# Axial attention: reduced maxima turned earlier in pair 0, weight squares moved, eps added on GpSimd, warm-up matmuls and an extra output buffer at the end

**Profile.** How to read it: one execution, slowest core, us unless ns; L and a number is a source line. 1 busy time by engine, 2 the same in 40 slices (tenths; PEclk the granted TensorE clock), 3 DMA queues, 4 the chain that set the end, 5 groups by cost and what they waited for, 6 DMA issues and landing times.

```text
span 300.9 us, 10723 instructions
## 1 busy us (share of the span) xinstructions
PE 271.1 (90%) x4200; PEld 224.6 (75%) x4200; DVE 247.2 (82%) x544; ACT 193.1 (64%) x288; POOL 197.4 (66%) x178
## 2 busy tenths in 40 slices
PE   2597697699999999999999999999999999999774
PEld 2476475478887878887878787878787888888653
DVE  1398784858899989999999999999999977777684
ACT  0101346675969697878787878787878887866220
POOL 8103384899896969696969696969696856350000
PEclk9997999999999999999999999999999999999799
DMA  5980000007476668575757576766666666676001
GB/s 154 302 198 0 1 2 2 2 13 182 108 169 152 158 161 186 128 173 140 172 142 169 144 166 147 165 149 161 153 159 155 158 160 161 159 168 150 17 20 54
DMA packets 34601, 38.84 MB, mean 129 GB/s; under 512 B 4880, under 2 KB 21904, under 8 KB 34576
## 3 DMA queue, kind: packets, MB, share of 16 engines
q1 hardware_dynamic: 33168, 37.77, 52.8%
q10 hardware_dynamic: 1408, 0.72, 0.8%
HBM read 4.92 MB, written 4.19 MB: 30 GB/s over the span
## 4 chain that ended last, share of the span: by engine, by line
PE 45%; DVE 17%; issue 10%; POOL 8%; SPq 7%; DMA 6%; ACT 5%; ACTq 0%; DVEq 0%; POOLq 0%
PE work_b L921 8%; PE work_a L921 7%; SPq L276 7%; PE score_ps L987 6%; PE sum_ps L1017 6%; PE attn_ps L1032 5%; DVE row_max L707 5%; PE sum_ps L1044 4%; DMA x_sb<-in_x 4%; POOL qk_part L385 3%; ACT probs L488 2%; PE score_ps L1003 2%; DVE ch_stats L651 2%; PE work_a L908 2%; DMA stack<-qk_part 2%
## 5 line engine op out<-in xcount | busy, mean ns | idle before, releaser
L385 POOL TENSOR_TENSOR qk_part<-qk,qk_part 128x512 f16<-128x512 f32 x56 | 64.1, 1166 | 35.6 <-ACT qk_part L463 35.6
L707 DVE TRANSPOSE_TENSOR_REDUCE row_max<-score_ps 128x32 fp32r<-128x1024 f32 x64 | 75.8, 1221 | 7.6 <-PE score_ps L977 4.8
L488 ACT ACTIVATE probs<-score_ps,exp_scale 128x1024 f32<-128x1024 f32 x64 | 67.8, 1112 | 17.7 <-PE score_ps L1003 17.0
L1017 PE MATMUL sum_ps<-probs,sum_cols 128*32 128x128 f32 x992 | 34.4, 280 | 0.0
L1032 PE MATMUL attn_ps<-probs,v_sb 128*32 128x128 f32 x992 | 33.6, 277 | 0.0
L1044 PE MATMUL sum_ps<-wo_sb,og 128*128 128x128 f32 x240 | 32.8, 279 | 0.0
L463 ACT CAST qk_part<-qk 128x512 f16<-128x512 f32 x56 | 32.2, 632 | 0.0
L987 PE MATMUL score_ps<-stack 128*128 128x128 f16 x448 | 30.1, 220 | 1.1 <-DMA stack<-qk_part 1.0
L987 PEld LDWEIGHTS score_ps<-stack 128*128 128x128 f16 x448 | 25.1, 98 | 7.1 <-issue 5.0
L1044 PEld LDWEIGHTS sum_ps<-wo_sb,og 128*128 128x128 f32 x240 | 29.2, 192 | 0.3 <-issue 0.2
L459 ACT COPY qk<-work_b 128x512 f32<-128x512 f32 x28 | 16.4, 587 | 19.1 <-PE work_b L921 19.1
(11 more groups left out here) (157 smaller groups left out, 628.4 us busy)
## 6 DMA issues: line engine op xcount, KB each, us to landing
stack<-qk_part SPq DMA_DIRECT2D x224, 128.0 KB, 2.4
out<-y_sb SPq DMA_DIRECT2D x32, 128.0 KB, 1.9
x_sb<-in_x SPq DMA_DIRECT2D x7, 512.0 KB, 8.2
x_sb<-in_x SPq DMA_DIRECT2D x2, 256.0 KB, 5.8
w_sb<-in_L_conv_Wkv ACTq DMA_DIRECT2D x1, 256.0 KB, 7.6
w_sb<-in_L_conv_Wq ACTq DMA_DIRECT2D x1, 128.0 KB, 6.5
w_sb<-in_L_conv_Wg ACTq DMA_DIRECT2D x1, 128.0 KB, 7.1
wo_sb<-in_L_conv_Wo ACTq DMA_DIRECT2D x1, 128.0 KB, 6.8
```

Source lines behind the costliest of these rows:

```text
L385: nc.gpsimd.tensor_tensor(qk_part[:, b, 2 * j + 1, g], qk[:, g, j], qk_part[:, b, 2 * j, g], ALU.subtract).then_inc(qk_lo, 1)
L488: nc.scalar.activation(probs[:, pb, HALVES[half]], score_ps[:, HALVES[half]], ACT.Exp, scale=exp_scale[:, 1:2]).then_inc(probs_sb, 1)
L707: nc.vector.tensor_reduce(row_max[:, quads, 0:SUM_BLOCKS], score_ps[:, quads].rearrange("p r k (c t) -> p r (k c) t", c=SUB), AX.X, ALU.ma ...
L1017: done = nc.tensor.matmul(to[q, :], sum_cols[:, k], probs[:, pb, r, k], start=k == 0, stop=k == HEAD_ROWS - 1)
```

**Timings so far.**

| what | value |
|---|---|
| median of 3 runs | 302.65 us (302.48 to 302.91) |
| profiled execution, time | 302.68 us |
| its span | 300.9 us |
| mean granted TensorE clock | 0.989 of full speed |
| PE busy | 271.1 us (90%) |
| VectorE (DVE) busy | 247.2 us (82%) |
| GpSimd (POOL) busy | 197.4 us (66%) |
| ScalarE (ACT) busy | 193.1 us (64%) |
| chain that ended last | PE 45%, DVE 17%, issue 10%, POOL 8%, SyncE queue 7%, DMA 6%, ACT 5% |

**Computes.**

```python
xn = group_norm(x, groups=32, eps=1e-5)            # mean, variance over all rows and tokens of 4 channels
ln = (xn - mean) * rsqrt(var + 1e-5) * ln_g + ln_b # per token, over 128 channels
q, k, v = split_heads(ln @ Wq) * 32**-0.5, split_heads(ln @ Wk), split_heads(ln @ Wv)   # 8 heads of 32
attn = softmax(q @ k.T)                            # per row and head, 128 x 128
o = (attn @ v) * sigmoid(ln @ Wg + bg)
y = x + (o @ Wo + bo)
```

**Modification.** Six things are changed. (1) The squares of the weights are computed on VectorE behind the fourth link of the group norm's chain, not between two channel statistics; their sum matmul follows the group matmuls in place of two warm-up products, and the reduction of that sum comes after both diagonals; GpSimd takes the low part of the v and gate weights ahead of the power for the weights. (2) The addition of eps to the layer norm's variance goes from VectorE to GpSimd, as an operation of its own ahead of the power. (3) For pair 0 the maxima are turned and shifted ahead of the first q, k products of rows 4 to 7, with two warm-up products between. (4) In the last step VectorE gates the attention of the previous step ahead of the row maxima. (5) In the last step TensorE runs four warm-up products ahead of each turn of the maxima and two behind it. (6) The last pair's output goes to a buffer of its own, in xg.

```diff
--- before.py
+++ after.py
@@ -44,6 +44,7 @@
 Q_PARTS = (0, 1, 0, 1)
 K_PARTS = (2, 2, 3, 3)
 WARM_UPS = (2, 6, 4, 3)
+END_WARM_UPS = 4
 FIRST_GN = 2
 STRIP_STEPS = 2
 SUB = P // DIM_HEAD
@@ -93,6 +94,7 @@
         gmean = sb("gmean", [P, P])
         rowsel = sb("rowsel", [P, QUADS, PAIR * HG, P], BF16)
         minus_half = sb("minus_half", [P, ROWS])
+        eps_cols = sb("eps_cols", [P, ROWS])
         ch_stats = sb("ch_stats", [P, STEPS, 6])
         ch_mv = sb("ch_mv", [P, 2])
         ch_dev = sb("ch_dev", [P, 4])
@@ -159,6 +161,7 @@
         first_lo = sem("first_lo")
         ln_bn = sem("ln_bn")
         ln_mv_ready = sem("ln_mv_ready")
+        ln_eps = sem("ln_eps")
         ln_pool = sem("ln_pool")
         xn_ready = sem("xn_ready")
         xt_ps = sem("xt_ps")
@@ -206,7 +209,6 @@
 
         block = ctx.enter_context(nc.Block())
         N_QK_W, N_W = 4, 4
-        SQUARES_AFTER, SUMS_AFTER = 7, 10
         QK_COLS, VG_COLS = slice(0, 2 * INNER), slice(2 * INNER, 4 * INNER)
         STACK_DMAS = QUADS * len(Q_PARTS)
         ALL_SLOTS = [divmod(n, QUADS) for n in range(STACK_DMAS)]
@@ -254,6 +256,7 @@
         out_bank = sum_ps[:, 1]
         last_attn = work_a[:].rearrange("p (g t) -> p g t", g=HG)
         last_sums = work_b[:, 0:P]
+        last_y = xg[:, 0, 0:PAIR]
 
         def gn_of_channels(i, rows=(gn_row[:, 0], gn_row[:, 1])):
             return rows[i].rearrange("p (a c) -> p a c", a=1).to_broadcast([P, ROWS, C])
@@ -289,9 +292,10 @@
                         sp.wait_ge(qk_lo, 4 * it - 4)
                     copy_stack(sp, b, slot, r, stacked[b])
 
-            def store(pair, buf):
+            def store(pair, buf, source=None):
+                source = y_sb[:, buf] if source is None else source
                 sp.wait_ge(y_rdy, pair + 1)
-                sp.dma_start(out_rows[:, bass.ds(PAIR * pair, PAIR), :], y_sb[:, buf]).then_inc(y_stored[buf], 16)
+                sp.dma_start(out_rows[:, bass.ds(PAIR * pair, PAIR), :], source).then_inc(y_stored[buf], 16)
 
             def step(it, b):
                 if from_step(it, STRIP_STEPS - 1) and has_next(it):
@@ -302,8 +306,9 @@
                     store(2 * it - 2, 0)
 
             steps_of(sp, step)
-            for pair in (2 * STEPS - 3, 2 * STEPS - 2, 2 * STEPS - 1):
+            for pair in (2 * STEPS - 3, 2 * STEPS - 2):
                 store(pair, pair % 2)
+            store(2 * STEPS - 1, 1, last_y)
             for buf in range(2):
                 sp.wait_ge(y_stored[buf], 16 * (H // PAIR // 2))
 
@@ -315,6 +320,7 @@
             nc.gpsimd.affine_select(out=ident[:], in_=ident[:], compare_op=ALU.not_equal, fill=1.0, base=0,
                                     pattern=[[-1, P]], channel_multiplier=1).then_inc(ident_ready, 1)
             nc.gpsimd.memset(minus_half[:], -0.5)
+            nc.gpsimd.memset(eps_cols[:], EPS)
             nc.gpsimd.memset(rowsel[:], 1.0)
             nc.gpsimd.memset(gmean[:], 1.0 / GC).then_inc(consts_zeroed, 1)
             pool.wait_ge(consts_zeroed, 2)
@@ -342,10 +348,10 @@
             pool.wait_ge(gn_chain, 4)
             nc.gpsimd.tensor_tensor(gn_col[:, 1:2], gn_col[:, 0:1], minus_half[:, 0:1], ALU.pow).then_inc(gn_rstd, 1)
 
+            w_lower(0, VG_COLS)
             pool.wait_ge(wscale, 4)
             nc.gpsimd.tensor_tensor(col_scale[:, 2], col_scale[:, 1], minus_half[:, 0:2], ALU.pow).then_inc(
                 wscale_pow, 1)
-            w_lower(0, VG_COLS)
 
             def group_norm(it, b):
                 rows = bass.ds(ROWS * it, ROWS)
@@ -361,7 +367,9 @@
 
             def ln_scale(it, b):
                 pool.wait_ge(ln_mv_ready, it + 1)
-                nc.gpsimd.tensor_tensor(ln_rstd[:, b], ln_mv[:, b, :, 1], minus_half[:], ALU.pow).then_inc(ln_pool, 1)
+                nc.gpsimd.tensor_tensor(ln_rstd[:, b], ln_mv[:, b, :, 1], eps_cols[:], ALU.add).then_inc(ln_eps, 1)
+                pool.wait_ge(ln_eps, it + 1)
+                nc.gpsimd.tensor_tensor(ln_rstd[:, b], ln_rstd[:, b], minus_half[:], ALU.pow).then_inc(ln_pool, 1)
 
             def layer_norm(it, b):
                 ln_scale(it, b)
@@ -650,8 +658,6 @@
                 dve.wait_ge(raw_xt, n + 1)
                 nc.vector.bn_stats(ch_stats[:, n], score_ps[:, n % QUADS].rearrange("p k t -> p (k t)")).then_inc(
                     raw_stats, 1)
-                if n == SQUARES_AFTER:
-                    weight_squares()
             dve.wait_ge(raw_stats, STEPS)
             nc.vector.bn_aggr(ch_mv[:], ch_stats[:].rearrange("p n k -> p (n k)")).then_inc(gn_chain, 1)
 
@@ -664,7 +670,7 @@
             cut(w_cut[:, VG_COLS], w_sb[:, VG_COLS]).then_inc(w_cut_rdy, 1)
             dve.wait_ge(gn_mm, 2)
             nc.vector.tensor_scalar(gn_col[:, 0:1], work_b[:, 0:1], EPS, None, ALU.add).then_inc(gn_chain, 1)
-            weight_bounds()
+            weight_squares()
 
             dve.wait_ge(ident_ready, 1)
             nc.vector.tensor_copy(turn_ident[:], ident[:])
@@ -676,6 +682,7 @@
                                            ALU.mult).then_inc(gn_chain, 1)
             dve.wait_ge(gn_chain, 6)
             nc.vector.tensor_scalar(gn_diag[:, 1], ident[:], gn_col[:, 2:3], None, ALU.mult).then_inc(gn_chain, 1)
+            weight_bounds()
             bounds_above_zero()
             dve.wait_ge(mask_rdy, 1)
             nc.vector.tensor_scalar(sub_mask[:], ident_cols[:], -1.0, None, ALU.mult).then_inc(mask_rdy, 1)
@@ -692,12 +699,7 @@
             def ln_combine(it, b):
                 for s in range(ROWS):
                     done = nc.vector.bn_aggr(ln_mv[:, b, s], ln_stats[:, b, s])
-                done.then_inc(ln_bn, 1)
-
-            def ln_variance(it, b):
-                dve.wait_ge(ln_bn, 2 * it + 2)
-                nc.vector.tensor_scalar(ln_mv[:, b, :, 1], ln_mv[:, b, :, 1], EPS, None, ALU.add).then_inc(
-                    ln_mv_ready, 1)
+                done.then_inc(ln_mv_ready, 1)
 
             def find_max(pair, n):
 
@@ -745,14 +747,15 @@
                 to = og[:, pb] if to is None else to[:]
                 nc.vector.tensor_tensor(to, gated[:], inv_sb[:], ALU.mult).then_inc(og_sb, 1)
 
-            def add_residual(it, half, pb, bank=out_bank):
+            def add_residual(it, half, pb, bank=out_bank, to=None):
                 pair = 2 * it + half
                 dve.wait_ge(y_ps, pair + 1)
                 dve.wait_ge(res_ready, it + 1)
-                if not is_int(pair) or pair >= 2:
+                if to is None and (not is_int(pair) or pair >= 2):
                     dve.wait_ge(y_stored[pb], 16 * it)
                 rows = bass.ds(PAIR * pair, PAIR)
-                nc.vector.tensor_tensor(y_sb[:, pb], bank[:, 0:PT].rearrange("p (s c) -> p s c", s=PAIR),
+                to = y_sb[:, pb] if to is None else to
+                nc.vector.tensor_tensor(to, bank[:, 0:PT].rearrange("p (s c) -> p s c", s=PAIR),
                                         x_sb[:, rows, :], ALU.add).then_inc(y_rdy, 1)
 
 
@@ -773,7 +776,6 @@
             ln_stats_of(0, 0)
             dve.wait_ge(ln_bn, 1)
             ln_combine(0, 0)
-            ln_variance(0, 0)
             powers_of_two()
             dve.wait_ge(ln_mv_ready, 1)
             dve.wait_ge(ln_pool, 1)
@@ -788,9 +790,8 @@
             first_xt_lower(0)
             first_group_offset(1)
             ln_stats_of(1, 1)
-            dve.wait_ge(ln_bn, 3)
+            dve.wait_ge(ln_bn, 2)
             ln_combine(1, 1)
-            ln_variance(1, 1)
             scale_of_exp()
 
             def first_lower_parts(it):
@@ -806,9 +807,8 @@
             find_max(0, 1)
             combine_max(0)
             ln_stats_of(2, 0)
-            dve.wait_ge(ln_bn, 5)
+            dve.wait_ge(ln_bn, 3)
             ln_combine(2, 0)
-            ln_variance(2, 0)
             first_lower_parts(1)
 
             def first_step():
@@ -817,34 +817,38 @@
                 combine_max(1)
                 cut_xt(2)
                 ln_stats_of(3, 1)
-                dve.wait_ge(ln_bn, 7)
+                dve.wait_ge(ln_bn, 4)
                 ln_combine(3, 1)
-                ln_variance(3, 1)
                 ln_stats_of(4, 0)
 
             def step(it, b):
                 if is_int(it) and it == 0:
                     return first_step()
                 invert(2 * it - 2)
+                if not has_next(it):
+                    gate_attention(it - 1, 1 - b, 0)
                 for n in range(2):
                     find_max(2 * it, n)
-                gate_attention(it - 1, 1 - b, 0)
+                if has_next(it):
+                    gate_attention(it - 1, 1 - b, 0)
                 combine_max(2 * it)
                 if from_step(it, 2):
                     add_residual(it - 2, 1, 1)
                 divide_by_sums(2 * it - 2, 0)
                 if has_third(it):
-                    dve.wait_ge(ln_bn, 2 * it + 7)
+                    dve.wait_ge(ln_bn, it + 4)
                 if has_second(it):
                     cut_xt(it + 2)
```

(31 more changed lines are left out.)

**Estimate beforehand.** TensorE was taken as nearly full in the steady steps, standing once a step for VectorE's late maxima. -3.6 + 0.4 - 1.1 - 0.8 = -5.1 us gave 297.5 us, shaded to 298.0 us, range 295.6 to 301.4 us.

**Outcome.** Faster: a run takes 0.5% less time than it did.

The changed kernel takes 300.60 us (median of 20 runs, 300.00 to 301.76) and the kernel before 302.37 us in the same comparison (median of 20, 299.88 to 305.35). The ratio is 0.995, 95% interval 0.9931 to 0.9969: faster by 0.5%, well under half of what was forecast. The profiled execution took 301.1 us with a span of 299.4 us.

The account below looks back on a forecast made before the run.

Parts of the forecast that it names:

- the opening: Start through the group norm: statistics ending earlier, -0.45 us, against +0.9 us in the group norm's chain; net +0.4 us.
- -0.45 us: Opening: without the squares among them, the channel statistics end with the last load, about 0.45 us earlier.
- +0.9 us: Group norm's chain: squares replace a 0.68 us reduction; with sum matmul and eps step on GpSimd, 0.9 us longer.
- The steady steps: Eps addition off VectorE's chain: TensorE's turn of the maxima needn't wait, 0.3 us a step over 12 steps, -3.6 us.
- 0.5 us that VectorE became earlier: Steady steps: without the eps addition the maxima end about 0.5 us earlier, most of it not gained.
- Pair 0: First pair: turn ran at 47.30, maxima ready at 45.7; exponentials 1.4 us earlier, following steps about -1.1 us.
- The end: Last steps: warm-ups together about +0.2 us, last addition 1.0 us earlier with its own buffer; net -0.8 us.
- The own buffer: End: the last addition waited 1.59 us for a store; with its own buffer it comes 1.0 us earlier.
- The warm-up products: End: win back some 1.6 us of lower clock, but cost time around turns and shifts; together about +0.2 us.

**Why the prediction was wrong.**

The main cause of the small gain is the opening. With the weight squares, their sum matmul and its reduction, and GpSimd's order put back where they were and everything else changed, the kernel took 297.57 us against 300.60 us for the whole change. The forecast of 298.0 us with a range of 295.6 to 301.4 us has the measured 300.60 us inside its range and the direction right (ratio 0.995, interval 0.9931 to 0.9969), but its 4.65 us of gain were 1.8 us.

**The opening was forecast at +0.4 us net; this is the step that failed.** It set -0.45 us for statistics that end earlier against +0.9 us for the group norm's chain. From the statistics to the first normalised rows the chain grew by 3.36 us, 8.56 to 11.92 us. Its parts in the trace: from the last group statistic to the first diagonal of the group norm's scales 1.10 us became 2.75 us (+1.65), from there to the first scaled rows (the group norm first applied to rows 0 to 3) 1.25 us became 2.76 us (+1.51), and the rest was 0.2 us. The squares at their old price in place of the reduction come to about +0.6 us (an estimate: 0.88 us and 0.44 us of short operations ahead of them, less the reduction's 0.68 us), so the +0.9 us named the sum matmul but left next to nothing for it. Three things were missing:

- GpSimd works while VectorE squares. The price of 0.88 us was read where GpSimd had nothing to do. Behind the group statistics GpSimd subtracts the low part of the v and gate weights at the same time, and the squares took 1.89 us. With only GpSimd's two operations put back in their old order they took 0.88 us and the kernel 299.85 us (ratio 0.9917). The Trainium skill, SBUF — State Buffer, "Who interferes with whom", says that a VectorE instruction with two SBUF inputs contends with a GpSimd instruction that reads SBUF, over a pair of ports that works as an exclusive lock. The trace agrees: the first square took 0.49 us, and the second, which began at 26.03 us, behind the start of GpSimd's operation (25.88 to 27.23 us), took 1.48 us.
- The sum matmul came in ahead of the diagonals' matmuls, and at the lower clock. It took 1.04 us among the turns of x, at a granted clock of 1.00; behind 2.58 us of idle TensorE it took 2.04 us, at a granted clock of 0.50. The diagonals were ready at 28.1 us and their matmuls ran at 29.50 us. With filling ahead of it the sum matmul took 1.02 us again, but the filling ran 3.89 us and ended too late: the stretch stayed at 11.90 us, and the kernel took 303.32 us, for what else no trace shows.
- The reduction of the sum waits for that matmul, and VectorE, which works in order, scales the first rows only behind it. Before, it was done ahead of the diagonals, in a gap.

The second and third hang on the squares' place: with only the squares put back among the statistics, and the sum matmul and reduction left where the change put them, the sum matmul took 1.10 us, the stretch 9.50 us and the kernel 298.91 us (ratio 0.9874, on another chip). The term of -0.45 us was too large: counted from where TensorE could begin on the last load of x, the statistics were ready 1.71 to 2.08 us later in four traces with the squares among them and 1.71 to 1.81 us later in three without, some 0.15 us in the mean. Of the 0.64 us by which they were ready sooner in the changed kernel, 0.44 us is that this load landed sooner.

**The steady steps were forecast at -3.6 us, as 0.3 us in each of 12 steps; the mechanism was right and the term too large.** From the shift of pair 0 to that of pair 25 the changed kernel saved 1.88 us, and the eps addition moved alone saved 2.13 us there; the kernel with that move alone took 300.44 us, ratio 0.9947. The gain is one TensorE turn of the maxima without its wait: 15.14 us a step became 14.90 us where pair 13 to pair 15 is measured, and over the steps it was 0.14 to 0.29 us, 0.22 us in the mean. And it is not in every step: of the twelve odd pairs from 1 to 23 nine had a turn of 0.33 us before, the three others 0.22 to 0.30 us and nothing to lose. The 0.33 us seen in a window of two steps had been taken for all twelve, and its 0.26 us of excess over 0.07 us as 0.3 us. Behind that TensorE is the chain without a gap, so the rest of the 0.5 us that VectorE became earlier is worth nothing. Between pairs 25 and 29 the changed kernel lost 0.31 us, with the stacks' copies on its chain of waits and one issue among them of 1.81 us (1.25 us at that place before); the other kernels lost between 0 and 0.3 us there.

**Pair 0 was forecast at -1.1 us and gave -1.38 us.** All five kernels with the earlier turn and shift, the changed one and four that differ from it in the opening alone, show 14.85 to 14.87 us from the first rows to that shift, whatever their opening, against 16.22 us where only the eps addition was moved, so the gain belongs to the earlier turn and shift.

**The end was forecast at -0.8 us and gave -1.27 us.** The own buffer gave its 1.0 us: the last addition came 0.04 us after its matmul, where it had come 1.04 us after it and waited for a store. The warm-up products had been forecast at +0.2 us: 1.6 us won back from the lower clock against 1.8 us of their own. From the shift of pair 29 to that of pair 31 the changed kernel gained 0.35 us, with a later stack copy against it: the shift of pair 30 came 0.85 us later, 0.4 us of it by the wait for the stacks, and that of pair 31 then 1.20 us sooner, since the sums and the products behind them took 1.08 and 1.06 us and not 1.93 and 1.88 us. So the saving was as forecast, and the products cost about 0.4 us a pair and not 0.9 us. They gain only where the clock would have fallen: with the eps addition moved alone and no such products it stayed up behind the shift of pair 30, and from there to the shift of pair 31 took 6.52 us against 6.92 us with them. In that trace it fell behind pair 31 instead; how often it falls, two traces can't say. The products, the earlier gating on VectorE and the buffer were not tried one by one; what each is worth is read from the traces.

Together: -0.64 + 3.36 - 1.38 - 1.88 + 0.31 - 1.27 = -1.5 us of span. The two misses that count are 2.3 us in the opening and 1.7 us in the steady steps; pair 0 and the end gave 0.75 us more than forecast.

**What to carry to other kernels.**

Take the price of an operation that is moved from the place it moves to: what the other engines do there, and whether TensorE has been idle, made 0.88 us into 1.89 us and 1.04 us into 2.04 us. Work that waits for a late input costs more than its own length where engines work in order: here one matmul and one reduction that need the moved squares held up the diagonals' matmuls and the first rows. A wait that is removed pays only down to the next one, so count how many steps have it before multiplying: 0.22 us in nine steps is not 0.3 us in twelve.

**What the runs showed of the hardware.**

- A VectorE instruction that overlaps a GpSimd instruction can have its wait inside its own duration and not as idle time: two squares of 128x256 took 0.88 or 1.89 us, a scaled diagonal of 128x128 took 0.27 or 1.28 us, and the addition on four columns 0.17 or 0.85 us. In all of the long ones GpSimd was on a 128x512 operation of 1.26 to 1.56 us; one short addition (0.17 us) too overlapped such an operation, in its last 0.14 us.
- In the last steps the lower clock came in one trace at one pair and in another trace at the next. TensorE stood idle for 1.08 and 0.79 us around the turn of the maxima at both pairs in both. In the kernel before, the sums of 1.93 us were those behind the shift of pair 30 (granted clock 0.51 from 281.4 to 284.8 us); with only the eps addition moved, these took 1.08 us (1.00) and those behind the shift of pair 31 took 1.94 us (0.57 from 285.4 to 288.6 us). None of the five traces with the warm-up products has a slow one. That the products steady the time is not shown: the kernel before ranged over 5.5 us in 20 runs and the changed one over 1.8 us in 20, but the changed one with filling ahead of the sum matmul, which has the same products at the end, ranged over 5.2 us in 10.
